# Values weighed in column tiles of 32, with the sums of their weights on GpSimd, TensorE and ScalarE

**Profiler page.** How to read it: one execution, slowest core, us unless ns; L and a number is a source line. 1 busy time by engine, 2 the same in 40 slices (tenths; PEclk the granted TensorE clock), 3 DMA queues, 4 the chain that set the end, 5 groups by cost and what they waited for, 6 DMA issues and landing times.

```text
span 224.3 us, 2932 instructions
## 1 busy us (share of the span) xinstructions
PE 206.0 (92%) x1075; PEld 105.1 (47%) x1075; DVE 143.5 (64%) x358; ACT 107.3 (48%) x166; POOL 62.2 (28%) x75
## 2 busy tenths in 40 slices
PE   6799899998899899979989997999999999998993
PEld 2464443554534335434443543444444343477873
DVE  2579865577744994556488663825875282698970
ACT  2540665297655545465355525375555567211110
POOL 8221000044120300003003258530077752017260
PEclk9799999999999999999999999699999999999998
DMA  4761000000000000000000000020000002000021
GB/s 104 144 153 36 3 0 0 0 1 3 1 0 0 0 0 3 0 0 0 3 0 1 0 3 1 0 47 0 3 0 0 0 3 48 0 0 3 0 47 47
DMA packets 3341, 3.67 MB, mean 16 GB/s; under 512 B 2176, under 2 KB 2432, under 8 KB 3328
## 3 DMA queue, kind: packets, MB, share of 16 engines
q1 hardware_dynamic: 3328, 3.50, 7.0%
HBM read 2.45 MB, written 1.05 MB: 16 GB/s over the span
## 4 chain that ended last, share of the span: by engine, by line
PE 69%; DVE 16%; ACT 8%; DMA 2%; POOL 2%; issue 2%; SPq 0%; DVEq 0%; POOLq 0%
PE acc L490 24%; DVE rowmax L1106 7%; PE ring L551 6%; PE ring L596 6%; PE ring L552 5%; PE ring L483 5%; PE ring L465 4%; PE acc L626 3%; ACT prob L899 2%; DMA xin<-in_x 2%; POOL sm L368 2%; PE ring L454 2%; PE ring L443 2%; PE ring L455 2%; DVE qst L1098 2%
## 5 line engine op out<-in xcount | busy, mean ns | idle before, releaser
L902 ACT ACTIVATE prob<-ring,shift 128x1024 f32<-128x1024 f32 x32 | 35.5, 1111 | 28.0 <-PE ring L552 27.9
L1106 DVE TENSOR_REDUCE rowmax<-ring 128x1 f32<-128x1024 f32 x32 | 37.9, 1219 | 15.6 <-PE ring L465 15.4
L899 ACT ACTIVATE prob<-ring 128x1024 f32<-128x1024 f32 x32 | 32.2, 1024 | 27.0 <-PE ring L483 27.0
L368 POOL TENSOR_TENSOR sm<-sm,minus_half 128x8 f32<-128x8 f32 x8 | 15.8, 1975 | 89.2 <-DVE sm L1149 89.2
L490 PE MATMUL acc<-prob,val 128*64 128x512 f32 x128 | 32.0, 622 | 0.4 <-ACT prob L899 0.4
L490 PE MATMUL acc<-prob,u 128*64 128x512 f32 x128 | 31.0, 606 | 0.0
L1245 DVE TENSOR_TENSOR prod<-ring,gate 128x1024 f32<-128x1024 f32 x16 | 19.4, 1221 | 9.7 <-PE ring L596 9.1
L483 PE MATMUL ring<-kst,qst 98*128 98x512 f32 x64 | 22.2, 436 | 3.1 <-DVE qst L1098 1.0
L551 PE MATMUL ring<-zst 128*128 128x512 f16 x64 | 24.6, 384 | 0.4 <-DVE rowmax L1106 0.4
L552 PE MATMUL ring<-zsw,zst 128*128 128x512 f16 x64 | 24.3, 379 | 0.0
L465 PE MATMUL ring<-qst,kst 96*128 96x512 f32 x64 | 22.5, 435 | 0.5 <-DVE rowmax L1106 0.4
(11 more groups left out here) (155 smaller groups left out, 310.8 us busy)
## 6 DMA issues: line engine op xcount, KB each, us to landing
xin<-in_x SPq DMA_DIRECT2D x8, 256.0 KB, 4.0
out<-ob SPq DMA_DIRECT2D x6, 128.0 KB, 2.3
e_in<-in_L_ffn_expert_w SPq DMA_DIRECT2D x2, 128.0 KB
out<-ob SPq DMA_DIRECT2D x4, 64.0 KB, 2.0
eb_in<-in_L_ffn_expert_b SPq DMA_DIRECT2D x8, 2.0 KB
wo<-in_L_conv_wo SPq DMA_DIRECT2D x2, 8.0 KB, 2.6
r_in<-in_L_ffn_router_w SPq DMA_DIRECT2D x2, 2.0 KB
w<-in_L_conv_wq SPq DMA_DIRECT2D x1, 16.0 KB, 3.6
```

What stands on the lines that cost most here:

```text
L368: pool.tensor_tensor(sm[:, 3, :], sm[:, 2, :], minus_half[:, :], ALU.pow).then_inc(s_rs, 1)
L899: act.activation(prob1[:, j % DEEP, :], flat(filled(act, f"st{j}", b)), ACT.Exp).then_inc(s_p1, 1)
L902: act.activation(prob2[:, j % DEEP, :], flat(filled(act, f"s{j}", b)), ACT.Exp, bias=shift[:, :], accum_out=rsum2[b % 2][:, j:j + 1]).then ...
L1106: dve.tensor_reduce(rowmax[:, tile:tile + 1], flat(filled(dve, f"mx{tile}", b)), AX.X, ALU.max).then_inc(s_mx, 1)
```

**Starting point.**

| | before |
|---|---|
| median of 2 runs | 226.4 us (226.35 to 226.45) |
| the profiled execution | 226.07 us, span 224.3 us |
| TensorE busy (PE) | 206.0 us, 92% of the span |
| VectorE busy (DVE) | 143.5 us, 64% |
| ScalarE busy (ACT) | 107.3 us, 48% |
| GpSimd busy (POOL) | 62.2 us, 28% |
| chain that ended last | PE 69%, DVE 16%, ACT 8%, POOL 2%, DMA 2%, issue 2% |

**Computes.**

```python
# x: (4, 64, 32, 32); wq, wk, wv: (32, 64); wo: (64, 32); xf = x as (b, c, n)
q = einsum('mc,bcn->bmn', wq, xf)
k = einsum('mc,bcn->bmn', wk, xf)
v = einsum('mc,bcn->bmn', wv, xf)
att = softmax(einsum('bmi,bmj->bij', k, q), axis=2)
agg = einsum('bij,bmj->bmi', att, v)
x = x + einsum('cm,bmn->bcn', wo, agg).reshape(b, c, h, w)
# then t = tokens of x; t = t + attention(ln(t)); t = t + experts(ln(t))
```

**Patch.** The values' tile loses its columns of ones and zeros (32 columns are left), and `weigh1` runs as four matmuls of 256 columns, each into 32 of the accumulator's partitions. The sums of the weights are made apart. In images 0 to 2 GpSimd adds the exponentials of the first 6, 5 and 6 tiles into one plane (`add_probs`), and TensorE multiplies that plane and the tiles left by ones into the accumulator's other columns (`sum_probs`). In image 3 ScalarE takes the exponential of the `mx` tiles in place and sums along the rows (`sum_row`), so that those buffers are released by ScalarE. An exponential waits until GpSimd has used the buffer that it overwrites. The row maxima are written negated, projection and division follow the new layout, and a few entries of the orders move. The diff, cut:

```diff
+QUARTER = N // 4
+
+
+ADDED = (5, 4, 5)
+LAST = B - 1
 
...
+def added(b, tile):
+
+    return sum(ADDED[:b]) + min(max(tile, 1), ADDED[b])
 
...
         wo4 = sb("wo4", [C, 4, M])
+        ones = sb("ones", [P, M])
         w1 = sb("w1", [P, 2, 3, M], F32R)
         w2 = sb("w2", [P, 2, 3, M], F32R)
         vx1 = sb("vx1", [P, M + C], F32R)
         vx2 = sb("vx2", [P, M + C], F32R)
-        wo_blk = sb("wo_blk", [P, 2, C + 1])
+
+        wo_blk = sb("wo_blk", [P, 4, C])
+        pick = sb("pick", [P, 4])
...
-        val = two("val", [P, T, C])
+        val = two("val", [P, T, M])
...
+            if name[:-1] == "mx" and b == LAST:
+                return s_se, int(name[-1]) + 1
...
+            def add_probs(b, tiles):
+
+                for j in tiles:
+                    pool.wait_ge(s_p1, T * b + j + 1)
+                    if j == 1:
+                        if b:
+                            pool.wait_ge(s_av1, b)
+                        pool.tensor_tensor(psum[:, :], prob1[:, 0, :], prob1[:, 1, :], ALU.add).then_inc(s_ps, 1)
+                    else:
+                        pool.tensor_tensor(psum[:, :], psum[:, :], prob1[:, j % DEEP, :], ALU.add).then_inc(s_ps, 1)
+                    pool.wait_ge(s_ps, added(b, j))
+
             pool.wait_ge(s_const, 5)
             split_x(1)
+            add_probs(0, range(1, 6))
             split_x(2)
+            add_probs(1, range(1, 3))
             rstd(0, s_ve1, s_rs1, sm1)
+            add_probs(1, range(3, 5))
             split_x(3)
             rstd(1, s_ve1, s_rs1, sm1)
+            add_probs(2, range(1, 3))
             rstd(0, s_ve2, s_rs2, sm2)
+            add_probs(2, range(3, 6))
             rstd(2, s_ve1, s_rs1, sm1)
...
+            def quarter(prob, q):
+
+                return prob.rearrange("p (h q n) -> p q h n", h=2, q=4)[:, q]
+
             def weigh1(b, j):
                 if j == 0 and b:
                     pe.wait_ge(s_agg, b)
                 if j == 0 and b == 3:
                     pe.wait_ge(s_gbs, 1)
-                weigh(acc1, val[b % 2], prob1, j, s_p1, s_av1, b)
+                pe.wait_ge(s_p1, T * b + j + 1)
+                for q in range(4):
+                    mm = pe.matmul(acc1[q * M:(q + 1) * M, 0:QUARTER], val[b % 2][:, j, :],
+                              quarter(prob1[:, j % DEEP, :], q), start=(j == 0),
+                              stop=(b == LAST and j == T - 1))
+                if b == LAST and j == T - 1:
+                    mm.then_inc(s_av1, 1)
+
+            def sum_probs(b):
+
+                for j in range(ADDED[b] + 1, T):
+                    for q in range(4):
+                        pe.matmul(acc1[q * M:(q + 1) * M, QUARTER:2 * QUARTER], ones[:, :],
+                                  quarter(prob1[:, j % DEEP, :], q), start=False, stop=False)
+                pe.wait_ge(s_ps, added(b, ADDED[b]))
+                for q in range(4):
+                    mm = pe.matmul(acc1[q * M:(q + 1) * M, QUARTER:2 * QUARTER], ones[:, :], quarter(psum[:, :], q),
+                                   start=False, stop=True)
+                mm.then_inc(s_av1, 1)
 
...
-                for t in range(4):
-                    o = (t % 2) * 2 * (C + 1)
-                    mm = pe.matmul(buf[:, t // 2, o:o + 2 * (C + 1)], agg[:, t * P:(t + 1) * P],
-                                   wo_blk[:, :, :].rearrange("p h c -> p (h c)"), start=True, stop=True)
+                    pe.wait_ge(s_wblk, 4)
+                for h in range(2):
+                    mm = pe.matmul(buf[:, h, 0:4 * C], agg[:, h * P:(h + 1) * P], wo_blk[:, :, :].rearrange("p q c -> p (q c)"),
+                              start=True, stop=True)
+                    if b < LAST:
+                        mm = pe.matmul(buf[:, h, 4 * C:4 * C + 4], agg[:, QUARTER + h * P:QUARTER + (h + 1) * P], pick[:, :],
+                                       start=True, stop=True)
...
             scores1(1, 2)
+            project_qk("q", 2)
             weigh_pair1(1, 0)
-            project_qk("q", 2)
...
             scores1(2, 0)
+            scores1(2, 1)
             att2_transposed(0)
-            scores1(2, 1)
...
             def exp1(b, j):
+                if j >= DEEP and b < LAST:
+                    act.wait_ge(s_ps, added(b, j - DEEP))
+                elif b:
+                    act.wait_ge(s_ps, added(b - 1, ADDED[b - 1]))
                 act.activation(prob1[:, j % DEEP, :], flat(filled(act, f"st{j}", b)), ACT.Exp).then_inc(s_p1, 1)
+
+            def sum_row(tile):
+
+                buf = filled(act, f"mx{tile}", LAST)
+                act.wait_ge(s_mx, T * LAST + tile + 1)
+                act.activation(flat(buf), flat(buf), ACT.Exp, bias=rowmax[:, tile:tile + 1],
+                               accum_out=rsum1[:, tile:tile + 1]).then_inc(s_se, 1)
 
...
+                width = QUARTER if b == LAST else CHUNK
+                act.activation(agg[:, 0:width], acc1[:, 0:width], ACT.Copy).then_inc(s_agg, 1)
 
...
+            sum_row(0)
+
+            copy_att2(0)
             exp1(2, 0)
-            copy_att2(0)
-            for j in range(1, 6):
-                exp1(2, j)
+            sum_row(1)
+            exp1(2, 1)
+            exp1(2, 2)
+            sum_row(2)
+            exp1(2, 3)
+            exp1(2, 4)
+            sum_row(3)
+            exp1(2, 5)
             round_w(0)
             exp1(2, 6)
             exp1(2, 7)
             gap_exp(0)
 
+            sum_row(4)
             exp2(1, 0)
             copy_agg(2)
             exp2(1, 1)
+            sum_row(5)
             exp2(1, 2)
             copy_gates(0)
             exp2(1, 3)
+            sum_row(6)
             copy_bias(0)
             exp2(1, 4)
             copy_high(2)
             exp2(1, 5)
             stack_swapped(2)
+            sum_row(7)
             exp2(1, 6)
             exp2(1, 7)
...
-                dve.tensor_reduce(rowmax[:, tile:tile + 1], flat(filled(dve, f"mx{tile}", b)), AX.X, ALU.max).then_inc(s_mx, 1)
+                dve.tensor_reduce(rowmax[:, tile:tile + 1], flat(filled(dve, f"mx{tile}", b)), AX.X, ALU.max,
+                                  negate=True).then_inc(s_mx, 1)
 
...
+                po = buf[:, :, 0:4 * C].rearrange("p h (q c) -> p q h c", c=C)
+                sums = buf[:, :, 4 * C:4 * C + 4].rearrange("p h q -> p q h")
+                r4 = rinv1[:, :].rearrange("p (q h) -> p q h", h=2)
+                if b == LAST:
+                    dve.wait_ge(s_se, T)
+                    sums = rsum1[:, :].rearrange("p (q h) -> p q h", h=2)
+                dve.reciprocal(r4, sums).then_inc(s_t1, 1)
                 dve.wait_ge(s_t1, b + 1)
-                dve.tensor_tensor(tdiv[:, :, :].rearrange("p (a t) c -> p a t c", a=2), po[:, :, :, 0:C],
-                                  r4.to_broadcast([P, 2, 4, C]), ALU.mult).then_inc(s_po, 1)
+                dve.tensor_tensor(tdiv[:, :, :].rearrange("p (q h) c -> p q h c", h=2), po,
+                                  r4.unsqueeze(3).to_broadcast([P, 4, 2, C]), ALU.mult).then_inc(s_po, 1)
```

More of the change, by code:

```diff
@@ L58 @@
           ("st6", 2), ("st7", 2), ("rt", 0), ("mx4", 3)]
-FIFTH = [("s0", 1), ("s1", 1), ("po", 2), ("mx5", 3), ("s2", 1), ("s3", 1), ("mx6", 3), ("s4", 1), ("e0", 0),
+FIFTH = [("s0", 1), ("s1", 1), ("mx5", 3), ("po", 2), ("s2", 1), ("s3", 1), ("mx6", 3), ("s4", 1), ("e0", 0),
          ("s5", 1), ("uT", 2), ("mx7", 3), ("e1", 0), ("s6", 1), ("e2", 0), ("s7", 1), ("mr", 3), ("e3", 0)]
@@ L144, in build @@
         prob2 = sb("prob2", [P, DEEP, N])
+        psum = sb("psum", [P, N])
         agg = sb("agg", [P, CHUNK])
         rinv1 = sb("rinv1", [P, T])
+        rsum1 = sb("rsum1", [P, T])
         tdiv = sb("tdiv", [P, T, C])
@@ L208, in build @@
         s_mx = sem("rowmax_ready")
+        s_se = sem("row_of_last_summed")
         s_nm = sem("negmax_split")
@@ L211, in build @@
         s_p1 = sem("probs1_ready")
+        s_ps = sem("probs1_added")
         s_av1 = sem("agg_summed")
@@ L304, in _ @@
                 sp.dma_start(w3[n * M:(n + 1) * M, :, :], w.unsqueeze(1).to_broadcast([M, 2, C])).then_inc(s_w3, 16)
-            sp.wait_ge(s_const, 1)
-            for h in range(2):
-                sp.dma_start(wo4[:, 2 * h, :], wo).then_inc(s_wol, 16)
+            sp.dma_start(wo4[:, :, :], wo.unsqueeze(1).to_broadcast([C, 4, M])).then_inc(s_wol, 16)
             load_x(1)
@@ L335, in _ @@
         def _(pool):
-            pool.memset(wo4[:, :, :], 0.0).then_inc(s_const, 1)
+            pool.memset(ones[:, :], 1.0).then_inc(s_const, 1)
             pool.memset(ident[:, :], 0.0).then_inc(s_pool, 1)
@@ L340, in _ @@
                                pattern=[[-1, P]], channel_multiplier=1).then_inc(s_const, 1)
[L341 to L344, removed]
+            pool.memset(nmax[:, :, :].bitcast(F32), 0.0).then_inc(s_pool, 1)
+            pool.wait_ge(s_pool, 2)
+            pool.memset(qst[0][ROW:ROW + 2, :].bitcast(F32), 1.0).then_inc(s_pool, 1)
             pool.wait_ge(s_pool, 3)
```

(60 more changed lines are left out.)

**Effect.** Slower: a run takes 6.1% more time than it did.

| | before | after |
|---|---|---|
| median | 226.02 us (10 runs, 224.31 to 226.46) | 239.7 us (11 runs, 238.6 to 241.95) |
| ratio after to before | | 1.0612, 95% interval 1.0577 to 1.0647 |
| the profiled execution | 226.07 us, span 224.3 us | 240.08 us, span 238.4 us |
| TensorE busy, mean granted clock | 206.0 us, 0.982 | 203.5 us, 0.943 |
| TensorE not busy (span less busy) | 18.3 us | 34.9 us |

The kernel became 6.1% slower, 13.7 us. The times of the experiments leave out slow executions, in which the clock was lower: one of four without the additions (with it the median there is 222.2 us), two of four with the roots first, three of four without the row sums, the one with the trace among them, and one of four without both.

What follows compares the result with a forecast made beforehand. The prediction took TensorE to bound the kernel where the change acts, busy 92% of the span. From 226.4 us it took off 9 net on TensorE and added 4 of waits: about 221 us, range 215.5 to 228.

Steps and rivals of the forecast that it cites:

- The gain on TensorE: Value weighing in column tiles saves 14 us over 16 pairs, row sums cost 5 us back; net about 9 us.
- the price of the additions: GpSimd's 14 added planes, estimated 2.6 us each, delay image 1's split of k and image 2's w transposes.
- the split of k some 3 us later: Image 1: two additions ahead of the 1.97 us reciprocal root move VectorE's split of k some 3 us later.
- some 2 us more: Image 2: the same order ahead of w's transposes, which TensorE reached only 0.18 us early, costs some 2 us.
- ScalarE's row sums: Eight extra sums, 1.1 us and an accumulator read each, hold maxima's buffers longer, but ScalarE is busy 48%.
- The strongest way to the other side: Four column tiles do not stream at once: no 14 us gain, 5 us of sums stay, about 231 us; slower had 0.14.

**Why the prediction was wrong.**

Forecast were 221 us, with 215.5 to 228 as range; 239.7 came.

**The cause of the slowdown.** GpSimd's additions hold VectorE. While one of them runs, a VectorE instruction with both inputs in SBUF, or a cast from SBUF to SBUF, does not proceed until it ends. Image 0's normalization (`u`, its cast to 16 bits and the cast's remainder) and image 1's split of k behind it, and later the normalized tokens for w (`wn`), fell behind additions in this way, and TensorE waited 9.0 and 5.0 us for them. Without the additions, and all else of the change in place, the kernel took 221.9 us, 1 to 2% less than before; four additions that nothing depends on, put into the kernel before, made it take 234.4 us (ratio 1.0369). The Trainium skill, "SBUF — State Buffer", section "Who interferes with whom", has this as a rule: a VectorE instruction with two SBUF inputs contends with a GpSimd instruction that reads SBUF, and so does one in a two-port mode such as a cast can enter; whichever comes second blocks for the whole of the other. By that rule `u` and its remainder would be held and an instruction with an operand in PSUM would not; the trace agrees, with 2.87 us for `u` in place of 0.69, and 0.69 us for the remainder of w, which reads PSUM, while an addition ran.

**The gain on TensorE was right.** Forecast were 0.87 us less for each of 16 pairs of weighed tiles, and 5 us for ten sums with ones, seven of tiles and three of added-up planes. A pair fell from 1.94 to 1.07 us; two tiles' sums held TensorE for 0.87 us and a plane for 0.54, so that all ten come to 4.7 us. The Trainium skill, "TensorE: Matmul & The Clock Gate", section "Part 3: Packing small matmuls — row/col tiling", has column tiles run at once; the trace agrees, with sixteen instructions of 256 columns in 1.07 us.

**The step that failed** was the price of the additions. The prediction let them cost only by standing ahead of roots in GpSimd's list: "the split of k some 3 us later", w's transposes "some 2 us more", and 4 us given back in all. This share was there: the root of image 1 began 3.2 us after its input was ready (52.06 to 55.24 us), and with the roots put ahead of the additions TensorE's wait for the split of k fell from 9.0 to 5.4 us and the time to 234.2 us. But the larger part was missing, that a running GpSimd instruction stops VectorE. In image 1 `u`, its cast and its remainder took 8.20 us in place of 1.81, 6.4 more: the first two behind additions, the remainder behind a split of x that the kernel before has too, and that the delay made it meet. In image 2 a 2.25 us instruction that takes 0.17 alone, and `wn` at 2.87 in place of 0.69, add 4.3. The two waits came to 14 us and not 5. The length of one addition was not the error: 2.43 us, where 2.6 were estimated.

**A second term was not in the sum:** the clock. Behind each of the two waits TensorE ran 4.7 us at a granted clock of 0.50, so about 4.7 us more were lost in all. Over the execution the mean granted clock fell from 0.982 to 0.943, and without the additions it was 0.998.

**The sum redone,** from the terms above: -13.9 for the pairs, +4.7 for the sums, +14.0 for the two waits, +4.7 for the low clock, +3.3 for TensorE's waits on buffers of image 3's maxima that ScalarE's row sums held longer, make +12.8 us of the measured 13.7. The rest are smaller waits that came and went (TensorE's waits of 1.5 us for a split of x and 1.3 for y came, of 3.9 us for ScalarE's copies of the attention's result 3.2 went). What each term is worth was not tried alone.

**The strongest way to the other side,** four tiles that do not run at once, did not happen; the time came out slower for another reason. ScalarE's row sums, priced at next to nothing because ScalarE is busy only 48%, are a smaller cost than the additions, but not nothing: besides the 3.3 us of waits, taking them out as well, beside the additions, brought 221.9 down to 220.4 us. Even then 5.8 us of the gain are seen (226.2 to 220.4), where the pairs less the sums should give 9.2. What the trace shows there are waits of 3.3 us for w, 1.5 for a split of x and 1.4 for y, and two stretches of low clock that cost an estimated 3.3 us; what causes these waits was not settled.

**What to carry to other kernels.**

An idle engine is not a free one. Before moving elementwise work to GpSimd, list VectorE's instructions with two SBUF inputs that will run at the same time, and count each as waiting for a whole GpSimd instruction if TensorE waits for it. In a profile this shows as VectorE instructions of the usual shape with several times their usual duration, not as idle time, so compare durations by group between the two traces before looking at waits. Price a new TensorE wait of several us with the low clock behind it as well: here about 2.4 us behind each of the two.

**What the runs showed of the hardware.**

VectorE and GpSimd took turns in the instructions named here: in the kernel before with three additions put in a row, one VectorE instruction got through for each addition (ends at 56.22, 58.74 and 61.49 us, beside three additions from 53.31 to 60.93 and a split of x behind them). Even an instruction on 128x8 elements, 0.17 us alone, was held for 2.25 us. Batch-norm statistics (1.10 us) and an operation with one input in PSUM (0.69 us for the remainder of w) ran during such additions unhindered, and so did image 0's row maxima, read from PSUM, at 1.2 us each beside five additions (28.67 to 40.89 us). So the price of an addition hangs on what VectorE does meanwhile.
